# A four-layer graph network on one core: two gather passes with more of their edges counted against near rows

**Profile.** One profiled execution on the slowest core, in us unless ns is written; L12 is line 12 of the kernel. 1 busy time (PEld: TensorE's weight loads), 2 busy tenths in 40 slices (PEclk: granted clock), 3 DMA queues, 4 the chain that ended last, 5 costly groups with the idle time before them and its releaser, 6 DMA issues. The chain is left out here.

```text
span 5243.9 us, 66189 instructions
## 1 busy us (share of the span) xinstructions
PE 3770.0 (72%) x14909; PEld 2350.3 (45%) x14914; DVE 2412.8 (46%) x8058; ACT 2333.0 (44%) x6527; POOL 3744.6 (71%) x3942
## 2 busy tenths in 40 slices
PE   5412777777775599467777777688788886688877
PEld 2301333333334444233433443466566665466655
DVE  6331566666653333132222223577777777322222
ACT  0301777777764211010000000455555555888886
POOL 3675777777777777667777777677777773577776
PEclk8755777777777799767777777788998887899999
DMA  2111333333330144354333333344334442433333
GB/s 60 55 46 37 106 106 106 106 106 106 106 98 7 35 156 147 94 161 122 111 112 112 111 111 111 92 109 108 107 108 108 109 108 69 123 114 114 114 114 102
DMA packets 277666, 527.87 MB, mean 101 GB/s; under 512 B 80566, under 2 KB 175259, under 8 KB 277049
## 3 DMA queue, kind: packets, MB, share of 16 engines
q0 software_dynamic: 176144, 422.24, 28.7%
q1 hardware_dynamic: 85200, 86.14, 5.0%
q10 hardware_dynamic: 15960, 15.41, 0.9%
HBM read 433.63 MB, written 89.82 MB: 100 GB/s over the span
## 5 line engine op out<-in xcount | busy, mean ns | idle before, releaser
L675 POOL DMA_INDIRECT got_attend_src_dst<-dram_gtab,gather_src x832 | 805.1, 968 | 272.6 <-issue 199.2
L577 POOL DMA_INDIRECT dram_rec_src<-rec_src x784 | 765.1, 976 | 287.4 <-issue 241.0
L1592 POOL DMA_INDIRECT got_rgcn<-dram_xtab,gather_of_type x831 | 789.2, 950 | 253.4 <-issue 159.6
L1773 POOL DMA_INDIRECT got_edge_mlp_src_dst<-dram_ptab,gather_src x832 | 786.6, 945 | 255.3 <-issue 212.9
L1695 PE MATMUL psS_rgcn<-got_rgcn,hot_rgcn 128*128 128x257 f32 x1662 | 759.6, 559 | 231.6 <-DMA got_rgcn<-dram_xtab,gather_of_type 194.4
L1899 PE MATMUL psS_edge_mlp_src_dst<-msg_edge_mlp_src_dst,hot_edge_mlp_src_dst 128*128 128x256 f32 x1664 | 674.4, 523 | 243.9 <-DVE sage_sums L1796 154.3
L1592 POOL DMA_INDIRECT got_gcn<-dram_htab,gather_rest x586 | 557.4, 951 | 178.4 <-PE psS_gcn L1695 98.1
L861 PE MATMUL psS_attend_src_dst<-msg_attend_src_dst,hot_attend_src_dst 128*128 128x264 f32 x1664 | 609.2, 452 | 89.9 <-DVE msg_attend_src_dst L747 79.7
L1695 PEld LDWEIGHTS psS_rgcn<-got_rgcn,hot_rgcn 128*128 128x128 f32 x1662 | 349.3, 255 | 604.9 <-issue 386.8
L1899 PEld LDWEIGHTS psS_edge_mlp_src_dst<-msg_edge_mlp_src_dst,hot_edge_mlp_src_dst 128*128 128x128 f32 x1664 | 353.2, 248 | 391.3 <-ACT msg_edge_mlp_src_dst L1863 322.5
L1815 DVE TENSOR_TENSOR pre_edge_mlp_src_dst<-got_edge_mlp_src_dst,psE_edge_mlp_src_dst 128x256 f32<-128x256 f32 x832 | 348.7, 419 | 281.1 <-DMA got_edge_mlp_src_dst<-dram_ptab,gather_src 274.0
(11 more groups left out here) (398 smaller groups left out, 5766.8 us busy)
## 6 DMA issues: line engine op xcount, KB each, us to landing
dram_xtab<-out_tab SPq DMA_DIRECT2D x48, 1024.0 KB
got_edge_mlp_src_dst<-dram_ptab,gather_src POOLq DMA_INDIRECT x832, 2.7
got_attend_src_dst<-dram_gtab,gather_src POOLq DMA_INDIRECT x832, 2.8
got_rgcn<-dram_xtab,gather_of_type POOLq DMA_INDIRECT x831, 2.8
dram_rec_src<-rec_src POOLq DMA_INDIRECT x784, 2.1
got_gcn<-dram_htab,gather_rest POOLq DMA_INDIRECT x586, 2.8
dram_gtab<-sums ACTq DMA_DIRECT2D x48, 132.0 KB
x_sb<-x_in SPq DMA_DIRECT2D x1, 6144.0 KB
```

The source lines that it names most:

```text
L577: nc.gpsimd.indirect_dma_start(edges.to, bass.IndirectOffsetOnAxis(edges.rec[:, column, PLACE:PLACE + 1].bitcast(I32), 0), edges.rec[:, co ...
L675: nc.gpsimd.indirect_dma_start(got[:, t % U, 0:w], None, table, bass.IndirectOffsetOnAxis(row_of[:, t:t + 1], 0)).then_inc(row_in[t % U], 16)
L1592: nc.gpsimd.indirect_dma_start(got[:, t % U, 0:D], None, table, bass.IndirectOffsetOnAxis(row_of[:, t:t + 1], 0)).then_inc(row_in[t % U], 16)
L1773: nc.gpsimd.indirect_dma_start(got[:, t % U, 0:width], None, table, bass.IndirectOffsetOnAxis(row_of[:, t:t + 1], 0)).then_inc(row_in[t % ...
```

**Timings so far.**

- median of three runs: 5256.96 us (5253.97 to 5257.91)
- the profiled execution: 5245.6 us
- its span, first to last instruction: 5243.9 us
- mean granted TensorE clock: 0.803
- TensorE, VectorE, ScalarE, POOL busy: 72%, 46%, 44%, 71%
- second pass, its gathers: 831, first start 2268.3, last 3309.4 us
- fourth pass, its gathers: 586, first start 4491.0, last 5225.6 us

**Computes.**

```python
dst = (6250 * uniform ** 2.0)                  # edges are sorted by dst
# layer 1 (RGCN):
xt = einsum('ni,rio->rno', h, weight)          # 8 relations, so 8 * 6250 rows
out = relu(segment_sum(xt[edge_type, dst], src) + bias)
# layer 3 (GCN):
h3 = segment_sum(dinv[src] * dinv[dst] * h[dst], src)
out = leaky_relu(h3 @ W + b)
```

**Patch.** The limit of near targets in the fourth pass rises from 640 to 1280, with 10 gathered tiles per bucket instead of 12 and 9 near tiles instead of 6. The second pass gets near edges too: those with targets below 128, in any of the 8 relations (1024 rows of the table), from the first 3 near tiles of each bucket, and 15 gathered tiles per bucket instead of 17, by a third list called most.

Since edges are sorted by target, near tile i of a bucket can hold only a certain span of targets. `reach` works it out from the distribution with 4.5 standard deviations to each side; the fourth pass makes the target's one-hot only over that span, and only the products whose span covers a block of 128 targets are made. By its formula the nine tiles of a full bucket span 1, 2, 3, 4, 5, 7, 6, 4 and 1 of the 10 blocks. `RgcnBehind.reached` compares on VectorE at the start of the second pass, and a target out of its span sets the flag of the guarded branch.

The one-hots of the sources move from ScalarE to VectorE (`near_to`). The one-hots of targets are made in groups of 3 tiles (one Relu for a group) into a single buffer `hot_of`; in the second pass a group is one tile. In the fourth pass the counts take 3 banks in one set instead of two sets of 2. The products with the near rows are spread, two blocks a step, from step 4 on. The rows of the fourth pass are held in the space of the attention's sums. The whole order makes one index list instead of two; the split stage counts for two limits and lays out three lists; the split order has 14 chunks (4 rest, 4 near with two index lists, 6 most) instead of 8 (5 and 3).

```diff
-WHOLE, REST, NEAR = 17, 12, 6
-DEEP = 5
+WHOLE, REST, NEAR = 17, 10, 9
+DEEP = 10
+SIGMAS = 4.5
+MOST, FIRST = 15, 3
+PRODUCT = 4
...
# split_stage
-            link(nc.vector.tensor_scalar(low[:, :], c.gather["dst"][:, 0:whole.n], float(P * DEEP), None, ALU.is_lt))
-            link(nc.vector.scalar_tensor_tensor(mine[:, :], c.rel["whole"][:, 0:whole.n], float(P), low[:, :], ALU.is_lt, ALU.mult))
...
+            for q, limit in enumerate((P * DEEP, P)):
+                link(nc.vector.tensor_scalar(low[:, q, :], c.gather["dst"][:, 0:whole.n], float(limit), None, ALU.is_lt))
+                link(nc.vector.scalar_tensor_tensor(mine[:, q, :], c.rel["whole"][:, 0:whole.n], float(P), low[:, q, :], ALU.is_lt, ALU.mult))
...
# RgcnBehind
+    def reached(self, dve):
+        nc, c, lay = self.nc, self.c, self.c.layouts["near"]
...
+        for i in range(lay.each):
+            lo, hi = reach(c, 0, i)
+            of = c.near_dst[:, 0:full].rearrange("p (b k) -> p b k", k=lay.each)[:, :, i]
+            nc.vector.tensor_scalar(miss[:, 0:full].rearrange("p (b k) -> p b k", k=lay.each)[:, :, i], of, float(P * lo), None, ALU.is_lt)
+            nc.vector.tensor_scalar(beyond[:, 0:full].rearrange("p (b k) -> p b k", k=lay.each)[:, :, i], of, float(P * hi), None, ALU.is_ge)
...
+def first_near(c):
+
+    rows = c.xtab.rearrange("(r n) d -> n r d", r=NREL)[0:P, :, :]
+    spans = [[(0, NREL)] * min(FIRST, n) for n in c.layouts["near"].counts]
+    return Near(c.near_type, [[c.sh.N, NREL], [1, P]], NREL, FIRST, D + 1, rows, 1, spans)
...
+def last_near(c):
+
+    rows = c.htab[0:DEEP * P, :].rearrange("(k p) d -> p k d", p=P)
+    spans = [[reach(c, b, i) for i in range(n)] for b, n in enumerate(c.layouts["near"].counts)]
+    return Near(c.near_dst, [[1, DEEP * P]], DEEP, NEAR, D, rows, 3, spans, c.acc[:, 0:DEEP, 0:D])
...
+def reach(c, b, i):
+
+    n = c.sh.E / c.sh.N * (c.sh.LAST if b == c.sh.NB - 1 else P)
+    rank = [n * math.sqrt(P * a / c.sh.N) for a in range(DEEP + 1)]
+    within = [a for a in range(DEEP) if rank[a] - SIGMAS * math.sqrt(rank[a]) < P * (i + 1)
+              and rank[a + 1] + SIGMAS * math.sqrt(rank[a + 1]) > P * i]
+    return (within[0], within[-1] + 1) if within else (DEEP - 1, DEEP)
...
# bucket_pass, VectorE
+            def near_to(b, i):
+
+                if near is None or b >= NB or not 0 <= i < near.tiles[b]:
+                    return
+                t = listed[b] + i
+                wait_count(dve, near_sums, b - 1)
+                nc.vector.tensor_scalar(hot_to[:, b % 2, i, :], c.iota[:, :], to[:, t:t + 1], None, ALU.is_equal).then_inc(near_tos, 1)
...
                 one_hot(t + HOT_LEAD)
+                near_to(b + 1, k)
                 if b:
                     after.vector(dve, b - 1, k)
...
# bucket_pass, ScalarE
-                nc.scalar.activation(apart[:, t % 2, 0:P], c.iota[:, :], ACT.Abs, bias=to[:, t:t + 1], scale=-1.0)
-                nc.scalar.activation(apart[:, t % 2, P:], wide[:, :], ACT.Abs, bias=of[:, t:t + 1], scale=-1.0).then_inc(near_gaps, 1)
...
+                wait_count(act, near_ofs, n - 1)
+                nc.scalar.activation(apart[:, n % 2, near.begins[b][i] - from_:near.ends[b][i] - from_], wide[:, P * a:P * z], ACT.Abs,
+                                     bias=of[:, t:t + 1], scale=-1.0).then_inc(near_gaps, 1)
...
+            def near_of(b, i):
...
+                wait_count(act, near_sums, b)
+                act.wait_ge(near_gaps, made_by[b] + i + 1)
+                nc.scalar.activation(hot_of[:, a:z], apart[:, n % 2, 0:z - a], ACT.Relu, bias=c.ones[:, 0:1],
+                                     scale=-1.0).then_inc(near_ofs, 1)
+
+            first_at = lay.each - near.tiles[0] - 1 if near is not None else 0
...
             for t, (b, k) in enumerate(where):
-                near_gap(b + 1, k - 2)
-                near_hot(b + 1, k - 3)
                 if near is not None and k == 3:
                     times_of(b)
                 if b:
                     after.scalar(act, b - 1, k)
+                near_gap(b + 1, k - first_at)
+                near_of(b + 1, k - first_at - 1)
...
# bucket_pass, TensorE
+                pe.wait_ge(near_tos, made_by[b + 1])
+                pe.wait_ge(near_ofs, grouped_by[b + 1])
+                wait_count(pe, times_made, b + 1 - twice)
+                for a in range(deep):
+                    there = [i for i, (x, y) in enumerate(near.spans[b]) if x <= a < y]
+                    for i in there:
...
+                if near is not None and PRODUCT <= k < PRODUCT + -(-near.deep // 2):
+                    near_product(b, range(2 * (k - PRODUCT), min(2 * (k - PRODUCT) + 2, near.deep)))
...
-                if near is not None and k == 6:
-                    near_product(b)
```

More of the change, by code:

```diff
@@ L1213, in _ @@
         def _(pool):
-            nc.gpsimd.iota(row_no[:, :], pattern=[[P * P, rest.chunks]], base=0, channel_multiplier=P,
+            nc.gpsimd.iota(row_no[:, :], pattern=[[P * P, longest]], base=0, channel_multiplier=P,
                            allow_small_or_imprecise_dtypes=True).then_inc(numbered, 1)
-            for x in ("rest", "near"):
+            for x in lists:
                 own_tiles(nc, pool, sh, c.layouts[x], room[x], own[x], roomy[x])
+            pool.wait_ge(fewer, 2)
         @block.vector
@@ L1247, in _ @@
+            link(nc.vector.tensor_tensor(late[0:NB, 5:6], c.counts["src"][0:NB, :], count[0:NB, 2:3], ALU.subtract))
+            nc.vector.tensor_tensor(late[0:NB, 2:3], late[0:NB, 4:5], room["rest"][0:NB, :], ALU.is_gt)
+            nc.vector.tensor_tensor(late[0:NB, 3:4], late[0:NB, 5:6], room["most"][0:NB, :], ALU.is_gt).then_inc(begun, 1)
             dve.wait_ge(laid, 1)
             dve.wait_ge(numbered, 1)
-            for x in ("rest", "near"):
+            for x in lists:
                 k = c.layouts[x].chunks
@@ L1261, in _ @@
         def _(pe):
-            pe.wait_ge(fewer, 1)
-            nc.tensor.matmul(ps[0:NB, 0:1], few[:, 0:NB], c.ones[:, 0:1], start=True, stop=True).then_inc(counted, 1)
+            pe.wait_ge(fewer, 2)
+            for q in range(2):
+                last = nc.tensor.matmul(ps[0:NB, q:q + 1], few[:, q, 0:NB], c.ones[:, 0:1], start=True, stop=True)
+            last.then_inc(counted, 1)
             pe.wait_ge(begun, 1)
-            pe.wait_ge(roomy["rest"], 5)
-            pe.wait_ge(roomy["near"], 5)
-            nc.tensor.matmul(ps[0:1, 8:10], c.ones[0:NB, 0:1], late[0:NB, 0:2], start=True, stop=True)
-            for x in ("rest", "near"):
+            for x in lists:
+                pe.wait_ge(roomy[x], 5)
+            nc.tensor.matmul(ps[0:1, 8:12], c.ones[0:NB, 0:1], late[0:NB, 0:4], start=True, stop=True)
+            for x in lists:
                 for k in range(c.layouts[x].chunks):
@@ L1464, in tensor_end @@
         pe.wait_ge(self.chain, 1)
-        all_max(nc, pe, None, self.psR, self.most, self.every, 3 * HEADS, self.steps, self.dense, self.diag, c)
+        all_max(nc, pe, None, self.psR, self.most, self.every, 3 * HEADS + 1, self.steps, self.dense, self.diag, c)
 class GcnBehind(Behind):
@@ L1536, in tensor_end, with __init__ @@
         return
+class Near:
+    def __init__(self, of, pattern, deep, tiles, cols, rows, group, spans, home=None):
+        self.of, self.pattern, self.deep, self.cols, self.rows, self.group = of, pattern, deep, cols, rows, group
+        self.spans, self.home = spans, home
+        self.tiles = [len(s) for s in spans]
+        self.ends = [list(itertools.accumulate(P * (z - a) for a, z in s)) for s in spans]
+        self.begins = [[0] + e[:-1] for e in self.ends]
+        self.width = max(e[-1] for e in self.ends)
+        self.group_width = max(e[min(i + group, len(e)) - 1] - s[i] for s, e in zip(self.begins, self.ends)
+                               for i in range(0, len(e), group))
+def first_near(c):
[12 more added lines that the diff above has]
+    return (within[0], within[-1] + 1) if within else (DEEP - 1, DEEP)
 def bucket_pass(nc, c, nm, table, row_of, rel_of, lay, behind, near=None):
@@ L1624, in times_of @@
                 wait_count(act, near_made, b)
-                for h, (a, z) in enumerate(((0, 4), (4, DEEP))):
-                    last = nc.scalar.copy(times[:, a:z, :].rearrange("p a q -> p (a q)"), psA[b % 2][h][:, 0:(z - a) * P])
+                for h in range(banks):
+                    a, z = 4 * h, min(4 * h + 4, deep)
+                    last = nc.scalar.copy(times[:, a:z, :].rearrange("p a q -> p (a q)"), psA[b % twice][h][:, 0:(z - a) * P])
                 last.then_inc(times_made, 1)
```

213 lines of the change are left out of this document (131 added, 82 removed).

**Estimate beforehand.** POOL's issue of gathers was taken to bound both passes. -122.9 (rgcn) - 112 (gcn) + 19 (order and split) = -216 us, with 11.4 carried over from profiled execution to median: 5041 us, range 5012 to 5115.

**Outcome.** Change in run time: -4.3%.

The changed kernel took **5033.11 us**, median of four runs (5020.01 to 5034.09), where the kernel before took 5256.69, median of four runs beside them (5253.97 to 5257.91): a ratio of 0.957, 95% interval 0.9553 to 0.9586. Forecast were 5041 us, with a range from 5012 to 5115.

A forecast was written before the change was run, and what follows sets the result against it.

The forecast's parts named there:

- POOL's gathers set both passes: Both passes last as long as their gathers, issued by POOL without pause; 98 fewer in rgcn give -122.9 us.
- gcn at 12.7 us a bucket: Fourth pass: POOL at 12.53, TensorE 12.2, ScalarE 11.5 us give 12.7 us per bucket, 622 us for 734.6: -112 us.
- The loop of one buffer: gcn's single buffer of one-hots: near_sum, copies, gaps, groups, aT and near_sum make 11.4 us, under TensorE's 12.2.
- Order and split, +19: Work added ahead of rgcn by split, order, ramps and rgcn's extra maximum: +19 us (12 to 28).
- the six further chunks: Split order: gathered chunks arrive every 1.69 us, so six more add +10.2 us.
- rgcn stays POOL's: Second pass: TensorE's 12.6 us at full clock (17.5 at 0.72) and ScalarE's 9.1 stay under POOL's 18.76 per bucket.
- between step 9 and the next near_sum at step 1, 7 gathers or 8.8 us later: In rgcn, ScalarE's 6.2 us of gaps and one-hots fit into the 8.8 us before the next near_sum.
- rival D: rgcn's TensorE stays at the low clock level, the pass 1235 us instead of 1041, total 5358 us; chance 0.05.
- B: gcn turns from POOL's to TensorE's or ScalarE's, 13.6 to 14.3 us per bucket: 5085 to 5119 us; chance 0.20.
- C: VectorE's extra one-hots slow the gathers: 5139 us (chance 0.05), or 5170 with the full 0.22 us each (0.01).
- E: A bucket overflows its lists or a target leaves its span; the guarded branch runs, over 4000 us; chance 0.01.
- F: No loss by coupling and ends hidden altogether: 5012 us; chance 0.04.

The follow-up runs named there:

- the version below 192: Changed kernel with rgcn's near targets below 192, 14 gathers a bucket, ring of 13: 5097.65 us; with ScalarE's gaps and one-hots from step 4, not 7: 4971.13 us.

**Why the prediction was right, and where not.**

- **POOL's gathers set both passes**: right. -121.0 for -122.9 in rgcn, one gather every 1.257 us for 1.254.
- **gcn at 12.7 us a bucket**: 12.6, -116.7 for -112. TensorE's dense bucket was put at 11.93 + 0.1 to 0.3 and is 12.25, with a bubble of 0.39. The clock of 0.95 that was held in reserve became 1.00. ScalarE has 404.12 / 35.7 = 11.3 us a bucket (11.5 forecast), VectorE 5.0 (5.3). The loop of one buffer is 11.9 where 11.4 was forecast, still under TensorE.
- **Order and split, +19**: +13.9. The split's share held: from the whole order's first gather to the split order's first 28.3 us before and 35.0 after, +6.7 for some 7.6 less 0.7. The largest mis-sized term is the six further chunks, 1.69 us each. That figure was the span of eight chunks on VectorE, start-up included, by seven. The gathers before (two lines) and after (first and last kind) are

```profile
L1135 POOL DMA_INDIRECT rows_order_split<-dram_rec_src,off_rest x5: 933/937/951, 2249.4 to 2254.4; - x5
L1135 POOL DMA_INDIRECT rows_order_split<-dram_rec_src,off_near x3: 933/937/937, 2255.6 to 2258.1; - x3
```

```profile
L1141 POOL DMA_INDIRECT rows_order_split<-dram_rec_src,off_most x6: 933/937/940, 2263.6 to 2269.8; - x6
L1141 POOL DMA_INDIRECT rows_order_split<-dram_rec_src,off_rest x4: 933/940/948, 2253.6 to 2257.4; - x4
```

  fourteen in 16.2 us, where eight took 8.7: 7.5 us for six, 1.25 each, which is POOL's pace again, not VectorE's. The ramp and the further maximum ahead of rgcn (+1.5) don't show: from the last of these gathers to rgcn's first there are 10.2 us before and 9.9 after.
- **rgcn stays POOL's**: right in the outcome, wrong in the reason. The step that failed is "between step 9 and the next near_sum at step 1, 7 gathers or 8.8 us later", which gave 6.2 us of work a slack of 2.6. It counted steps of gathered tiles at POOL's pace and gave the near sums no length of their own, but ScalarE's program is in order, and its gaps begin when the layer behind has come through TensorE, behind the near sums and products. The chain is about 16.7 of 18.8 us where the near sums run at full clock, which leaves 2.1, and 17.9 where they run at the low level, which leaves 0.9. The prediction had the low level only as rival D, for all of TensorE's work; in the chain it took doubled near sums, or a single gather less, to make it cost time.
- **Rivals**: B didn't come, by 0.3 us a bucket of gcn; the chance of 0.20 for it was fair. C is refuted by VectorE's added work. D didn't come in the changed kernel: denser TensorE work came with a higher mean clock; a part of it, near sums at the low level, cost time in the two kernels whose chain filled the bucket. E's branch didn't run. F's 5012 needed front costs to vanish, and they didn't.
- **The difference to the median**: 11.4 us carried over from the profiled execution; that of after lies 13.1 below its median.

The forecast was 8 us too high. In the profiled span it was 10.4 too high: gcn 4.7, order and split 5.1 (2.7 of it the chunks), the stages that the change doesn't touch 2.5, less 1.9 for rgcn; from the span to the median 15.5 us came on top instead of the 13.1 carried over, which gave 2.4 back. That so much of it nearly cancels is luck, but each pass by itself lies within 5 us of its term.

**What to carry to other kernels.**

Count for each engine its work per round, and then walk every buffer's chain through the engines once: a chain of 16.7 to 17.9 us hid here behind engines with 9 us (ScalarE, 286.94 us in 32 buckets) and 15.5 us (TensorE, 496.80) of work. In a kernel whose engines run in order, work for the next round goes into waits that ScalarE has anyway (between its copy of the counts and the copy of the layer behind), not behind the last of them: that alone was worth 139 us in the version below 192. When an engine is one step from the bound, test it by adding work to it: doubling the near sums brought the chain to light.
